# h brought to rows by VectorE in 32 by 32 blocks instead of by TensorE, with the features reordered and the bias added on ScalarE

## What was changed

TensorE's transposes of h and the PSUM bank that they used are gone. On VectorE one instruction per chunk transposes h_t in blocks of 32 by 32 from SBUF to SBUF, where it added bo before. So that the blocks of two chunks lie side by side in a row of h, the host reorders the features: partition 32a+n of chunk c holds feature 256a+32c+n. Two chunks are stored together, in four DMAs (one for each 32 partitions) of 256-byte runs. The bias bo is added on ScalarE, in place in h_t, once act_lo has been made from it. The 512 KB load of bo spread over the partitions is gone.

```diff
-AT_QS = AT_HN + 4096
+AT_QS = AT_HN + 8192
...
-    h_cols = h_d.rearrange("b (t p) (c n) -> b c p t n", p=P, n=P)
+    h_blocks = h_d.rearrange("b (t p) (a j n) -> b a j p t n", p=B, a=P // B, n=2 * B)
...
-        hn_sb = [at(f"hn_sb{k}", [P, TT, P], AT_HN + 2048 * k) for k in range(2)]
+        hn_sb = [at(f"hn_sb{k}", [P, BLOCKS, 2, B], AT_HN + 4096 * k) for k in range(2)]
...
             # SyncE
-            def store_h(m):
-                sp.wait_ge(hn_copied, m + 1)
-                sp.dma_start(h_cols[m // KC, m % KC], hn_sb[m % 2][:]).then_inc(hn_stored[m % 2], 16)
+            def rows(i, c):
+                if c % 2:
+                    sp.wait_ge(hn_copied, KC * i + c + 1)
+                    j = (KC * i + c) // 2
+                    for a in range(P // B):
+                        sp.dma_start(h_blocks[i, a, c // 2], hn_sb[j % 2][B * a:B * a + B]
+                                     .rearrange("p t k n -> p t (k n)")).then_inc(hn_stored[j % 2], 16)
...
             # TensorE
-            def h_rows(i, c):
-                m = KC * i + c
-                pe.wait_ge(h_ready, m + 1)
-                wait(pe, hn_copied, m)
-                for t in range(TT):
-                    mm = pe.transpose(ps_hn[:, t * P:(t + 1) * P], h_t[m % 3][:, t * P:(t + 1) * P], ident[:])
-                mm.then_inc(hn_mm, 1)
...
             # VectorE
-            def copy_h_rows(m):
-                c = m % KC
-                if m == 0:
-                    dve.wait_ge(bo_in, 16)
-                dve.wait_ge(hn_mm, m + 1)
-                wait(dve, hn_stored[m % 2], 16 * (m // 2))
-                dve.tensor_tensor(hn_sb[m % 2][:], ps_hn.rearrange("p (t n) -> p t n", t=TT),
-                                  bo_b[:, c * P:(c + 1) * P].unsqueeze(1).to_broadcast([P, TT, P]), ALU.add).then_inc(hn_copied, 1)
+            def rows(i, c):
+                m = KC * i + c
+                j = m // 2
+                dve.wait_ge(h_shifted, m + 1)
+                wait(dve, hn_stored[j % 2], 16 * P // B * (j // 2))
+                dve.transpose(hn_sb[j % 2][:, :, m % 2, :], h_t[m % 3][:].rearrange("p (t n) -> p t n", n=B)).then_inc(hn_copied, 1)
...
             # ScalarE
+            def add_bias(m):
+                act.wait_ge(hlo_done, m + 1)
+                act.activation(h_t[m % 3][:], h_t[m % 3][:], ACT.Identity, bias=bo_c[:, m % KC:m % KC + 1]).then_inc(h_shifted, 1)
+
+            def flush(i, c):
+                if c == KC - 2:
+                    add_bias(KC * i + KC - 1)
+
             def select(i, c):
                 m = KC * i + c
+                if c:
+                    add_bias(m - 1)
                 act.wait_ge(h_ready, m + 1)
...
             # host
+    def by_blocks(a):
+        a = np.asarray(a)
+        return a.reshape(*a.shape[:-1], P // B, KC, B).swapaxes(-3, -2).reshape(a.shape)
```

More of the change, by code:

```diff
@@ L28 @@
 LOG = R + NR
+B = 32
+BLOCKS = TOK // B
 SCALE = float(HD) ** -0.5
@@ L60 @@
 AT_HN = AT_H_T + 6144
-AT_QS = AT_HN + 4096
+AT_QS = AT_HN + 8192
 AT_STAGE = AT_QS + 8192
 AT_A_RHS = AT_STAGE + 16384
-AT_BO = AT_A_RHS + 2304
-AT_WO_SB = AT_BO + 4096
+AT_WO_SB = AT_A_RHS + 2304
 Q_FIRST = (0, 1, 5, 4, 6, 7, 2, 3)
@@ L91, in split @@
         return [("split", PLACE[what, k]) for k in ks]
-    def rows(i, c):
-        return [("rows", i, c), ("flush", i, c)]
     def up(i, c, between=(), ahead=()):
-        return ([("rows", i, c - 2), ("copy", i, c - 2)] if c >= 2 else []) + [*ahead, ("update", i, c), *between, ("select", i, c)]
+        return ([("rows", i, c - 2)] if c >= 2 else []) + [*ahead, ("update", i, c), *between, ("select", i, c)]
     out = []
@@ L105, in first_phase @@
     out += [("route", 0), ("keys", 5)] + split("B", 2, 3) + [("keys", 6), ("expand", 0, 0)] + split("V", 0)
-    out += [("keys", 7), ("keys_out",), ("expand", 0, 1)] + split("V", 1) + [("values", 0)] + split("V", 2) + [("bias_in",)]
+    out += [("keys", 7), ("keys_out",), ("expand", 0, 1)] + split("V", 1) + [("values", 0)] + split("V", 2) + [("mask_in",)]
     for c in range(KC - 1):
@@ L109, in first_phase @@
     out += up(0, 7, split("Q", 5, 4), [("values_out",)])
-    beside = {0: {1: rows(0, 6) + split("Q", 6) + [("key_parts", 0)], 2: rows(0, 7) + split("Q", 7) + [("key_parts", 1)],
+    beside = {0: {1: [("flush", 0, 6)] + split("Q", 6) + [("key_parts", 0)], 2: [("flush", 0, 7)] + split("Q", 7) + [("key_parts", 1)],
                   3: split("Q", 2) + [("mask",), ("key_parts", 2)], 4: split("Q", 3) + [("key_parts", 3)], 5: [("route", 1)]}}
     for i in range(1, NB):
-        beside[i] = {n: rows(i, 5 + n) if n in (1, 2) else [] for n in range(KC)}
+        beside[i] = {n: [("flush", i, 5 + n)] if n in (1, 2) else [] for n in range(KC)}
         if i < NB - 1:
@@ L151, in second_phase @@
     left = {s: [("query", last, 0, s + 2)] for s in range(6)}
-    left[0] += [("rows", last, KC - 1), ("flush", last, KC - 1)]
+    left[0] += [("flush", last, KC - 1)]
     left[4] += [("exit_high", last, 0, 0)]
@@ L188, in output_group, with xattn_kernel @@
     return (4 * (p - 1), c % 2) if c >= 6 else (4 * (p - 2) + 1 + c // 2, c % 2)
-def xattn_kernel(nc, xT, ctxT, mask, BT, rW, rb, WqT, WkT, WvT, bqkv, WoT, bo, ln_g, ln_b, out):
+def xattn_kernel(nc, xT, ctxT, mask, BT, rW, rb, WqT, WkT, WvT, biases, WoT, ln_g, ln_b, out):
     x_v = xT.rearrange("b (k p) t -> b k p t", p=P)
@@ L218, in xattn_kernel @@
         ident = sb("ident", [P, P])
-        bias_c = sb("bias_c", [P, 3, KC])
-        bq_c, bk_c, bv_c = (bias_c[:, k, :] for k in range(3))
+        bias_c = sb("bias_c", [P, 4, KC])
+        bq_c, bk_c, bv_c, bo_c = (bias_c[:, k, :] for k in range(4))
         rw_c = sb("rw_c", [P, KC, NR])
@@ L262, in xattn_kernel @@
         a_rhs = at("a_rhs", [P, KC, LOG], AT_A_RHS)
-        bo_b = at("bo_b", [P, H], AT_BO)
         ctx_t = at("ctx_t", [P, KC, NB * V], AT_U)
@@ L300, in xattn_kernel @@
         ps_up = [ps[:, 4, :], ps[:, 5, :]]
-        ps_hn = ps[:, 6, :]
         ps_u = [ps[:, 7, :], ps[:, 6, :]]
@@ L310, in xattn_kernel @@
         ident_set, ident_ready, warm_set = sem("ident_set"), sem("ident_ready"), sem("warm_set")
-        small_in, bo_in, mask_in, x_in = sem("small_in"), sem("bo_in"), sem("mask_in"), sem("x_in")
+        small_in, mask_in, x_in = sem("small_in"), sem("mask_in"), sem("x_in")
         rw_in, rb_in = sem("rw_in"), sem("rb_in")
@@ L327, in xattn_kernel @@
         hhi_done, hlo_done = sem("hhi_done"), sem("hlo_done")
-        hn_mm, hn_copied = sem("hn_mm"), sem("hn_copied")
+        h_shifted, hn_copied = sem("h_shifted"), sem("hn_copied")
         hn_stored = [sem(f"hn_stored{k}") for k in range(2)]
@@ L403, in _, with mask_load @@
             sp.dma_start(rb_b[:], rb.unsqueeze(0).to_broadcast([P, NR])).then_inc(rb_in, 16)
-            sp.dma_start(bias_c[:], bqkv).then_inc(small_in, 16)
-            def bias_in():
-                sp.dma_start(bo_b[:], bo.unsqueeze(0).to_broadcast([P, H])).then_inc(bo_in, 16)
+            sp.dma_start(bias_c[:], biases).then_inc(small_in, 16)
+            def mask_load():
                 sp.dma_start(mask_i[:], mask.rearrange("b v -> (b v)").unsqueeze(0).to_broadcast([P, NB * V])).then_inc(mask_in, 16)
@@ L428, in values_out @@
                                      kv_sb[g][:, l, :].bitcast(F32)).then_inc(v_stored[g], 16)
-            def store_h(m):
-                sp.wait_ge(hn_copied, m + 1)
-                sp.dma_start(h_cols[m // KC, m % KC], hn_sb[m % 2][:]).then_inc(hn_stored[m % 2], 16)
-            def update(i, c):
-                if c >= 2:
-                    store_h(KC * i + c - 2)
+            def rows(i, c):
[5 more added lines that the diff above has]
+                                     .rearrange("p t k n -> p t (k n)")).then_inc(hn_stored[j % 2], 16)
             def select(i, c):
@@ L443, in flush @@
             def flush(i, c):
-                store_h(KC * i + c)
+                rows(i, c)
             def store_q(n, place):
@@ L551, in step @@
                     for k in range(2):
-                        sp.wait_ge(hn_stored[k], 16 * ALL // 2)
+                        sp.wait_ge(hn_stored[k], 16 * P // B * ALL // 4)
                 if s == 15:
@@ L574, in step @@
                         (load_res if load else store_out)(n)
-            run({"half": half, "split": split, "key_parts": key_parts, "values_out": values_out, "bias_in": bias_in, "update": update, "select": select,
+            run({"half": half, "split": split, "key_parts": key_parts, "values_out": values_out, "mask_in": mask_load, "rows": rows, "select": select,
                  "flush": flush, "exit_low": exit_low, "pair_out": pair_out, "output_weight_in": output_weight_in,
@@ L655, in expand @@
                     pe.wait_ge(u_ready, TT * i + t + 1)
-                    if t == 1:
-                        wait(pe, hn_copied, KC * i)
                     if t >= 2:
@@ L739, in p_transposed @@
                 wait(pe, plo_done, n - 1)
-                if n == 0:
```

(39 more changed lines are left out.)

## The computation

```python
# x: 4 x 512 x 1024 (tokens), ctx: 4 x 64 x 1024, float32 throughout
w = softmax(x @ router_W.T + router_b)                  # 8 experts
a_sum = einsum('bsh,arh->bsr', x, lora_A)               # lora_A is ctx, 4 parts of 64 rows
y = einsum('bsr,nhr->bsnh', a_sum, lora_B)
h = nan_to_num(x + 0.5 * einsum('bsn,bsnh->bsh', w, y), nan=0, posinf=1e4, neginf=-1e4)
Q = h @ Wq.T + bq;  K = ctx @ Wk.T + bk;  V = ctx @ Wv.T + bv      # 32 heads of 32
attn = softmax(where(mask, Q K^T / sqrt(32), -inf))
z = h + (attn V) @ Wo.T + bo                            # h is needed again here, token by token
out = layernorm(z) * ln_g + ln_b
```

## The kernel as it stood

| what | before |
|---|---|
| profiled execution / span, us | 671.83 / 669.9 |
| TensorE busy, share of span | 658.7 us, 98% |
| VectorE busy | 480.9 us, 72% |
| ScalarE busy | 298.4 us, 45% |
| TensorE share of the chain of waits | 94%, of it L681 (transposes of h) 2.0% |
| L681 transposes | 128, in 32 groups of 4 |
| L880 VectorE add of bo, PSUM to SBUF | 32 of 128x512, mean 0.69 us |
| L1111 ScalarE h_t to act_hi | 32 of 128x512, mean 0.63 us |
| VectorE busy from 50 to 90 us | 35.3 of 40 us |
| stores to h_rows | 32 of 256 KB in 512-byte runs |
| DMA busy share from 60 to 100 us / over the span (queue q1) | 0.76 / 50.4% |

### Profiler output for the unedited kernel

The page is one execution under the profiler, slowest core; times in us unless marked ns, Lnnn a source line. Parts: engine busy times, 40 slices in busy tenths (PEclk is TensorE's granted clock), DMA queues, the critical chain, the costliest instruction groups (busy, mean ns, idle before and its releaser), DMA issues.

```text
span 669.9 us, 10841 instructions
## 1 busy us (share of the span) xinstructions
PE 658.7 (98%) x3687; PEld 571.9 (85%) x3687; DVE 480.9 (72%) x917; ACT 298.4 (45%) x903; POOL 205.2 (31%) x215
## 2 busy tenths in 40 slices
PE   8999999999999999999999999999999999999995
PEld 7988879888988889888888989888888898898884
DVE  5778894578547774577566687888888888888634
ACT  5462262112231032311156676666766766666511
POOL 0110001100020002000433343656656566566653
PEclk9999999999999999999999999999999999999998
DMA  8946692435683357711665993424434344513311
GB/s 303 389 132 194 173 331 104 160 95 191 217 296 115 93 210 261 272 58 49 237 189 214 377 363 81 143 91 161 109 101 169 99 165 116 159 64 112 125 64 64
DMA packets 86503, 114.67 MB, mean 171 GB/s; under 512 B 23728, under 2 KB 59184, under 8 KB 86448
## 3 DMA queue, kind: packets, MB, share of 16 engines
q1 hardware_dynamic: 86256, 113.72, 50.4%
q10 hardware_dynamic: 192, 0.26, 0.1%
HBM read 67.81 MB, written 46.14 MB: 170 GB/s over the span
## 4 chain that ended last, share of the span: by engine, by line
PE 94%; DVE 2%; DMA 1%; ACT 1%; SPq 1%; issue 0%; DVEq 0%; ACTq 0%
PE ps L587 27%; PE ps L589 27%; PE ps L588 27%; PE ps L649 4%; PE ps L744 4%; PE ps L681 2%; PE ps L661 1%; DMA ctx_t<-ctxT 1%; PE ps L620 1%; PE ps L621 1%; PE ps L623 1%; SPq L381 0%; DVE w_lo L817 0%; DVE z_sb L1026 0%; DVE q_sb L919 0%
## 5 line engine op out<-in xcount | busy, mean ns | idle before, releaser
L587 PE MATMUL ps<-wo_hi,cx_hi 128*128 128x512 f32 x256 | 104.5, 408 | 0.0
L1146 ACT ACTIVATE s_sb<-s_sb,s_min 128x64 f32<-128x64 f32 x256 | 86.2, 338 | 36.9 <-DVE s_min L945 36.9
L587 PE MATMUL ps<-act_hi,w_hi 128*128 128x512 f32 x256 | 101.4, 396 | 0.3 <-DVE kv_sb L827 0.3
L589 PE MATMUL ps<-wo_hi,cx_lo 128*128 128x512 f32 x256 | 100.3, 392 | 0.0
L588 PE MATMUL ps<-wo_lo,cx_hi 128*128 128x512 f32 x256 | 100.2, 391 | 0.0
L589 PE MATMUL ps<-act_hi,w_lo 128*128 128x512 f32 x256 | 99.9, 390 | 0.0
L588 PE MATMUL ps<-act_lo,w_hi 128*128 128x512 f32 x256 | 99.9, 390 | 0.0
L1210 POOL TENSOR_TENSOR u_sb<-a_sb,w_sb 128x512 f32<-128x512 f32 x16 | 18.6, 1183 | 247.1 <-DVE w_sb L861 241.1
L1111 ACT ACTIVATE act_hi<-h_t 128x512 fp32r<-128x512 f32 x32 | 20.2, 633 | 156.9 <-DVE h_t L909 156.9
L1228 POOL TENSOR_TENSOR s_sb<-s_sb,s_min 128x256 f32<-128x256 f32 x64 | 39.4, 616 | 134.6 <-DVE s_min L945 134.6
L940 DVE SCALAR_TENSOR_TENSOR s_sb<-ps,mask_f 128x512 f32<-128x512 f32 x64 | 44.2, 691 | 46.4 <-PE ps L589 44.8
(11 more groups left out here) (118 smaller groups left out, 1528.1 us busy)
## 6 DMA issues: line engine op xcount, KB each, us to landing
q_cols<-q_sb SPq DMA_DIRECT2D x32, 512.0 KB, 3.3
qb<-q_cols SPq DMA_DIRECT2D x64, 256.0 KB, 3.7
x_sb<-xT SPq DMA_DIRECT2D x32, 256.0 KB, 3.1
h_rows<-hn_sb SPq DMA_DIRECT2D x32, 256.0 KB, 3.1
output_weights<-wo_sb SPq DMA_DIRECT2D x32, 256.0 KB, 3.0
z_sb<-h_rows SPq DMA_DIRECT2D x16, 512.0 KB, 4.3
out<-z_sb SPq DMA_DIRECT2D x15, 512.0 KB, 2.8
stage<-WvT SPq DMA_DIRECT2D x8, 512.0 KB, 5.0
```

The costliest lines, as they stand in the source:

```text
L587: pe.matmul(dst, lh, rh, start=(first and j == 0), stop=False)
L589: mm = pe.matmul(dst, ll, rh, start=False, stop=(last and j == n - 1))
L1146: act.activation(s_sb[c % 4][:, h, :], s_sb[c % 4][:, h, :], ACT.Exp, bias=s_min[c % 2][:, h:h + 1], scale=-1.0, accum_out=s_sum[c % 2][:, ...
```

## Timing with the edit

Run time went down by 1.7%.

The changed kernel takes 660.22 us, the median of 4 runs (659.94 to 661.26), the kernel before 671.65 us in the runs beside it (671.24 to 671.88). The ratio is 0.9832 with a 95% interval of 0.982 to 0.9844: 11.4 us less.

A forecast was written before the change was run, and what follows sets the result against it. TensorE was taken to bound the kernel: 671.6 us less 14.4 for the transposes, plus 0.5 for VectorE and 0.8 for ScalarE's addition in the first batch, gave 658.5 us, range 656.3 to 663.0 us.

The forecast's parts named there:

- The main cause of the gain: TensorE, busy for 98% of the span, bounds the kernel; removing its 32 groups of transposes of h gives back their time.
- The size of that term: Between TensorE's matmuls, each of 32 groups of four transposes costs 0.45 us by distance of starts; removal frees 14.4 us.
- The transpose on VectorE: One block transpose per chunk on VectorE, estimated at the 0.69 us of the add that it replaces.
- The first batch: VectorE's 0.37 us idle per chunk loses 0.5 us over six chunks; chunk 7's addition ahead of the Q weight's split, 0.8.
- The step that failed: In batches 1 to 3 VectorE idles over 1 us per chunk, so none of TensorE's gain is lost there.
- The stores: Stores of h move the same bytes in twice as many runs beside half-idle DMA engines; counted as nothing.
- side estimate: A block transpose of 1.2 us on VectorE would cost only some 5 us in the first batch, giving 663 us.

## Afterwards

### Why the prediction was right, and where a step of it failed

**The main cause of the gain.** The prediction was that the kernel is bound by TensorE and gets back the time that its 32 groups of four transposes cost. That holds. With the groups put back as filler (transposes of the identity matrix that nobody reads or waits for) and the rest of the change kept, the kernel took 671.64 us, ratio 0.9999 (0.9991 to 1.0008) to the kernel before. The gain of 11.4 us is TensorE's time for the transposes, less the waits that opened once it was gone.

**The size of that term.** It was put at 0.45 us a group, 14.4 us, from the distance of starts around one group. The router's products run once per batch, and their starts cut a trace into parts; the last four parts lost eight groups each. With the wait for the last chunk of x taken out of the way, the three of them behind the first batch were 3.92, 3.74 and 3.78 us shorter than before, 0.48 us a group, some 15.3 us for all. The term was 0.9 us too small, because its row ended too early. In the trace of before the cost is 0.45 us up to the second product behind a group, but the next ten products still start a few ns further apart: a whole round of 24 products takes 5.94 us with a group in it and 5.44 us without, 0.49 us (0.44 us for the groups right ahead of the router). A reader who had taken the busy times would have gone wrong by more: one such transpose is busy for 0.27 us, four one after the other would be 1.1 us. The Trainium skill, TensorE: Matmul & The Clock Gate, section Part 4: PE-mode transpose, gives about 275 ns for one in a kernel's context, beside a figure for bfloat16. The trace of before agrees with 272 ns for float32, and shows beside it that this is not what one costs in a stream of products.

**The transpose on VectorE.** It was taken at the 0.69 us of the add that it replaced, as an estimate without a row. It took 0.70 us (median of 32, 0.687 to 0.711), so VectorE's load did not change. The Trainium skill, VectorE: DVE Perf Modes, section The three transpose paths, says that this transpose works in blocks of 32 by 32 only and does not turn a full tile of 128. The changed kernel is built on that: it needs four stores for a pair of chunks, each placing one quarter of the partitions.

**The first batch.** The prediction lost 1.3 us there: 0.5 us because VectorE idles less per chunk (0.37 us) than TensorE gains, and 0.8 us because the bias addition of chunk 7 stands ahead of a weight's split on ScalarE. From the first batch's router to the second's the trace became 2.30 us shorter, of the 3.8 us that eight groups are worth, so 1.5 us were lost. With only that addition moved behind the split this part became 1.06 us shorter and TensorE's wait for the weight was gone: that step held, at 1.06 us instead of 0.8. The remaining 0.4 us are VectorE's, near the 0.5 us put on it, but they were not lost chunk by chunk as the prediction said. TensorE kept its 5.44 us a chunk and waited in none of the six; VectorE, with rounds of 5.47 us where it had taken 5.94 with 0.37 us of waiting, fell behind, and TensorE paid for it in one place, the first product of Q, where its wait for the values' low parts grew from 0.31 to 0.91 us. With each block transpose done twice VectorE's round grew to 6.00 us, TensorE's stayed at 5.44, and this one wait grew to 3.47 us; the part took 3.4 us more.

**The step that failed** is "In batches 1 to 3 VectorE idles over 1 us per chunk, so nothing is lost there". It looked at VectorE's idle time in the middle of a batch, where it waits over 1 us for TensorE in each chunk; at the end of a batch it has the low parts of Q to make as well, and before the change it idled 0.20 us in the 12.5 us up to the last h. 2.0 us were lost there, in two places: the router's products wait for the last chunk of x (1.0 and 0.7 us of waiting), whose load can start only when VectorE has made the last h. Before, TensorE reached the router 3.26 us after that load was issued; without the transposes it would have been 1.64 us, and the load took 2.75 us. When the last chunk of x was given a semaphore of its own, so that seven of the router's products (1.51 us) could run ahead of it, both waits were gone, the two parts of the trace in which they lay became 1.15 and 0.85 us shorter, and the kernel took 657.8 us. The transposes had hidden a load, and the faster engine uncovered it; VectorE, packed at that place, could not make h earlier by as much as TensorE came earlier.

**The stores.** Twice as many runs of half the length were counted as free. For the time of the kernel they were: with TensorE's groups put back as filler and the new stores in place, all four of the later parts of the trace were within 0.02 us of the kernel before. The Trainium skill, DMA: Bandwidth & Descriptors, section Specifications, asks for at least 512 bytes for full line rate. The traces agree in direction: the main queue's packets took about 117 us more of engine time, summed over 16 engines (52.3% of 659.5 us against 50.4% of 669.9 us), though it moved 0.5 MB less. A store of 128 KB in 256-byte runs landed in 3.0 us where one of 256 KB in 512-byte runs took 3.1 us. No engine waited for them.

**The sum.** 15.3 us from the groups, less 1.5 us in the first batch, less 2.0 us for x, makes 11.8 us; measured were 11.4 us. Of the 0.4 us between, 0.3 lie in the last part of the trace: 0.1 is the slower start of the router's products right behind their wait, and the rest was not traced to a cause. The predicted 13.1 us had the gain 0.9 us too small and the losses 2.2 us too small, so that 658.5 us came out for 660.2 us, inside the range; that it came so near is in part luck, as the two errors partly cancelled. Its side estimate, that a block transpose of 1.2 us would still leave some 663 us, was too low for a like load: with each transpose done twice, 0.53 us more per round of VectorE, the kernel took 664.9 to 681.8 us, and in its profiled execution (672.4 us) TensorE's clock fell behind the longer waits.

### What to carry to other kernels

Work that is taken from the bounding engine gives back the distance of starts around it, not its busy time, until the next wait; read that distance over a whole round, as here the last tenth of it lay behind the second product. So look beyond the idle time of the other engines, and at it place by place: for each wait of the bounding engine that ends early today, take the time from the issue of its load or the last step ahead of it, and subtract what the change removes between the two. And when an engine gets an instruction in front of older work, ask what stands behind it in its order: one addition of 0.7 us that waited for another engine cost 1.1 us here.

### What the runs showed of the hardware

A block transpose of 128x512 float32 from SBUF to SBUF on VectorE took 0.70 us, the same as an elementwise operation with two float32 inputs of that size (0.69 us).

ScalarE's addition of a bias in place in SBUF took 0.72 us; its plain copy of the same size from the same buffer took 0.63 us. Nothing was run to tell why.

TensorE's clock made the cost of waits uneven. In the changed kernel waits of 1.0 and 0.7 us ahead of the router left the granted clock at 1.00 in the stretches of 5 us around and behind them. In the kernel with doubled transposes a wait of 2.1 us, followed by the router's small products, was followed by over 10 us at 0.50 (1.2 GHz), and the first product after a wait of 3.5 us took 0.77 us (0.47 us behind a wait of 0.9 us in the changed kernel) and the next ones ran 0.43 us apart instead of 0.23 us for some 3 us. The same program took 664.9 us with a mean clock of 0.993 and 681.8 us with 0.969. The difference between its executions goes with the mean clock; that it comes from such falls alone was not shown, as only one of them has a trace.
